# A gated cross-attention and expert block on 8 cores: a new order of the attention part, and the gates of both halves by tanh

## Chip, cores and metric

One Trainium2 chip, all 8 cores. Each core computes 4 of the 32 sequences and no core speaks to another. The metric is the device time in microseconds of one launch, which is that of the slowest core; lower is better.

## What is computed

The reference, cut to its core (x and ctx are 32 x 128 x 128, f32):

```python
q, k, v = heads(layernorm(x) @ Wq.T + bq), heads(ctx @ Wk.T + bk), heads(ctx @ Wv.T + bv)   # 16 heads of 8
scores = where(mask == 0, -1e9, q @ k.T / sqrt(8))
x = x + tanh(g_xattn) * (softmax(scores) @ v @ Wo.T + bo)
h = layernorm(x) @ Wm + bm                      # cut into 8 tokens of 16 for the experts
w = softmax(h_token @ expert_emb)               # 16 experts, the best two are kept
e_out = gelu(h_token @ W1[e] + b1[e]) @ W2[e] + b2[e]
x = x + tanh(g_ffn) * (sum of w[e] * e_out over the best two, @ Wo2 + bo2)
```

## The kernel before

A core's 4 sequences are two **halves** of 2 sequences (256 token columns). Every engine has its program written out by hand in one `build` function, and waits on counting semaphores; within an engine the order of the text is the order of the work. PE has one queue, so an instruction that waits holds everything behind it.

**Attention.** For half 0 and 1: keys (`k_proj`), the norm (`stats`, `rstd`, `norm1`), its transpose (`x_turn`), queries (`q_proj`) and values (`v_proj`). ScalarE copies them from PSUM (`keys_high`, `keys`, `x_copy`, `quads`, `queries`, `v_copy`). So that 4 heads fit one matmul, keys and queries are spread to masked copies: `k_diag` (VectorE's `diagonal`, ScalarE's `apart`) and `q_diag` (`queries_apart`, POOL, L299). Then, for each sequence b of 4:
- four *peaks* (b, i): a mask product (`peak_mask`, L937) and a bf16 key product (`peak_product`, L958) into one of two banks, and VectorE's maximum over it (`peak`, L451);
- `max_turn` (L971) and VectorE's `shift` (L456) turn the maxima into shifts; `score_masks` (L937), `scores` (L993) and `shifted` (L1003) build the shifted scores in four banks;
- ScalarE's two exponentials `exps(b, h)` (L786, 128x1024 each) end them;
- `values_sum(b)` and `weights_sum(b)` (L1012, 16 f32 matmuls each), VectorE's `denominator` (a reciprocal, L487) and `attended` (L492).
After two sequences: `attn_out` (L1035), `residual` (L497), the second norm, `x2_turn` (L912), `h_proj` (L1051), `logits` (L1059).

**Gates of a half.** The logits less their best go through an exponential (half 0, ScalarE, L865) or, in half 1, through tanh: with t = tanh(l/8), (1+t)/(1-t) = exp(l/4), and its fourth power is exp(l). VectorE does 1-t (`gate_root`), the reciprocal (`gate_over`, L572) and the product (`gate_rise`, L578); POOL squares twice (`powers`, L359). In the trace a table load stands between the last Exp and the first GELU, and none around the tanh of half 1, which runs between GELUs. VectorE finds the best two experts (ranks, ties, `chosen`), sums the exponentials (`gate_sum`), inverts the sum (`gate_inverse`, L587); the product of exponentials and picks is `kept` (L601 on VectorE for half 0). POOL scales it (`gate_shares`, L385) and cuts it into three bf16 parts (`share_parts`).

**Experts.** 32 units n, 16 for a half: `first_product(n)` (L1127, two matmuls), GELU over 128x1024 (ScalarE, L884), and after every two units `second_product` (L1144). The operand `h_stk` is h in three bf16 parts, repeated. For half 0 the parts are made by VectorE, and its first two tokens come by a short way on PE (`first_stacks`, L1102, and VectorE's `ahead_copy`, L607). All else goes out to memory and back by DMA: `h_store` three times (L252) and `h_load` once (L259). For half 1 POOL makes the parts (`h_parts(1)`, L348 to L352), and this stands in its program **behind** `gate_shares(0)` and `share_parts(0)`:

```python
            rstd(1, mv2, ve2, rs2, ln2_mv, ln2_ve, ln2_rs)
            gate_shares(0)
            share_parts(0)
            h_parts(1)
```

Unit 16, the first of half 1, waits for that load, and PE does nothing else meanwhile. Behind unit 1 PE does `attn_out(1)`, behind unit 4 `x2_turn(1)`, behind 6 `h_proj(1)`, behind 8 `logits(1)`; `GATES_AT` and `REP_AT` place the gates' transposes and repeats. At the end VectorE multiplies gates and outputs, PE sums over experts and projects, SP stores.

Warm-up matmuls on zeros (L900, L1191) stand at the start of PE's program, `WARM_UP` of them ahead of `k_proj(0)` and `WARM_ON` behind it.

Of the kernel before, what the change touches and what calls it, by code (L numbers as in the profile page):

```python
# [53 lines left out]
WARM_UP, WARM_ON = 7, 9  # L54
# [24 lines left out]
def build(nc, x0, pack_a, pack_b, pack_c, pack_d, pack_e, mask_q, mask_k, w1, out):  # L79
    with ExitStack() as stack:  # L80
# [30 lines left out]
        warm = sb("warm", [P, 512], BF16)  # L111
        tgx, tgf, spare = sb("tgx", [P, 1]), sb("tgf", [P, 1]), sb("spare", [P, 1])
# [27 lines left out]
        gates = [{n: sb(f"{n}{g}", TK) for n in ("lg", "lg_sh", "th", "ex", "tie1", "tie2", "hot1", "hot2", "lg2", "share", "share_left")} |  # L140
# [14 lines left out]
        def held(k):  # L155
# [22 lines left out]
        tanh_ready, tb_ready = sem("tanh_ready"), sem("tb_ready")  # L178
# [7 lines left out]
        xT_ps, xT_sb, q_ps, q_all, q_diag_ready = (sem(n) for n in ("xT_ps", "xT_sb", "q_ps", "q_all", "q_diag_ready"))  # L186
# [7 lines left out]
        lg_ps, lg_sb, shift_ready, ex_ready, gden_ready, grcp_ready, share_ready = (  # L194
            sem(n) for n in ("lg_ps", "lg_sb", "shift_ready", "ex_ready", "gden_ready", "grcp_ready", "share_ready"))
# [699 lines left out]
        def _(pe):  # L895
# [77 lines left out]
            def score_masks(b):  # L973
# [393 lines left out]
```

## Time and profile before

| what | us |
|---|---|
| median of 3 runs | 97.75 (97.26 to 98.17) |
| the profiled execution | 98.07 |
| its span on the slowest core, core 3 | 96.5 |
| spans of the eight cores | 94.1 to 96.5 |
| PE busy, of the span | 82.9 (86%) |
| VectorE (DVE) busy | 62.4 (65%) |
| ScalarE (ACT) busy | 61.1 (63%) |
| GpSimd (POOL) busy | 47.6 (49%) |

The span runs from the first to the last instruction of a core; 1.57 us of the profiled execution lie outside it. A timeline row gives the start, the duration, engine, line, operation, output and inputs; in brackets the idle time ahead of it on its engine and who ended it. A row of several instructions (x2, x9) gives the time from the first start to the last end.

### The profile page before, as it was taken

How to read it: one execution, taken by the hardware profiler on the slowest of the kernel's cores; microseconds unless marked ns; L12 is line 12 of the kernel's file. 1: busy time of each engine (PE TensorE's matmuls, PEld its weight loads, DVE VectorE, ACT ScalarE, POOL GpSimd, SP SyncE). 2: the span in 40 equal slices, each digit the busy share in tenths (PEclk: the TensorE clock that was granted, in tenths of full speed). 3: DMA queues.
4: the chain of work that ended last, by engine and by line, in shares of the span. 5: the costliest groups of instructions: out<-in, count | busy, mean ns of one | idle time of the engine just before them, and what ended most of it. 6: DMA issues, size and time to landing. Idle time of an engine off the chain costs nothing.

```text
span 96.5 us, 2294 instructions; the slowest of 8 cores (94.1 to 96.5 us)
## 1 busy us (share of the span) xinstructions
PE 82.9 (86%) x710; PEld 36.4 (38%) x710; DVE 62.4 (65%) x130; ACT 61.1 (63%) x88; POOL 47.6 (49%) x62
## 2 busy tenths in 40 slices
PE   3979975899899886794979499999999999999980
PEld 1233552432346733352733043213233343334470
DVE  1037465685997358707786983799969655558741
ACT  3231189895347025047398959999898999988210
POOL 6830568999895901200000408880707799753100
PEclk9999999999999999999999999999999999999999
DMA  0899991000000000000440000221400000000003
GB/s 0 287 117 278 321 315 48 0 0 3 7 3 10 7 0 0 3 7 22 141 121 1 0 7 0 82 84 25 138 0 7 0 0 0 0 3 7 0 6 102
DMA packets 4801, 5.20 MB, mean 54 GB/s; under 512 B 326, under 2 KB 4022, under 8 KB 4662
## 3 DMA queue, kind: packets, MB, share of 16 engines
q1 hardware_dynamic: 4646, 4.85, 18.0%
q10 hardware_dynamic: 144, 0.21, 0.6%
q8 instruction: 6, 0.10, 0.4%
q14 instruction: 5, 0.04, 0.1%
HBM read 3.98 MB, written 1.05 MB: 52 GB/s over the span
## 4 chain that ended last, share of the span: by engine, by line
PE 51%; DVE 14%; DMA 11%; issue 9%; POOL 6%; ACT 4%; DVEq 1%; POOLq 0%; ACTq 0%; SPq 0%
PE psum L1144 9%; PE psum L1127 8%; PE psum L1012 5%; DMA sb_a<-pack_a 4%; PE psum L937 4%; PE psum L1191 4%; DMA h_stk<-h_scr 4%; PE psum L1092 3%; PE psum L993 3%; DVE rden L487 3%; DMA h_scr<-h_part 3%; PE psum L1160 2%; PE psum L958 2%; PE psum L1035 1%; PE psum L924 1%
## 5 line engine op out<-in xcount | busy, mean ns | idle before, releaser
L884 ACT ACTIVATE hid<-psum 128x1024 f32<-128x1024 f32 x32 | 31.3, 1024 | 3.1 <-PE psum L1127 2.9
L1127 PE MATMUL psum<-h_stk,w_stk 128*128 128x512 bf16 x64 | 18.8, 381 | 0.6 <-ACT hid L884 0.3
L1144 PE MATMUL psum<-hid,sb_e 128*32 128x512 f32 x128 | 17.0, 604 | 0.0
L786 ACT ACTIVATE prob<-psum 128x1024 f32<-128x1024 f32 x8 | 7.9, 1023 | 9.6 <-PE psum L1003 9.6
L451 DVE TENSOR_REDUCE m_sb<-psum 128x4 f32<-128x512 f32 x16 | 10.6, 685 | 4.1 <-PE psum L958 4.1
L286 POOL TENSOR_SCALAR ve<-mv 128x2 f32<-128x2 f32 x4 | 0.9, 238 | 23.4 <-DVE mv L508 18.4
L378 POOL TENSOR_TENSOR w_rep<-w_rep 128x512 f32<-128x512 f32 x7 | 8.8, 1277 | 3.4 <-DVE w_rep L640 2.7
L1127 PEld LDWEIGHTS psum<-h_stk,w_stk 128*128 128x128 bf16 x64 | 4.8, 97 | 14.9 <-issue 14.3
L299 POOL TENSOR_SCALAR q_diag<-q_full,sb_a 128x256 f32<-128x256 f32 x8 | 7.3, 924 | 1.3 <-ACT q_full L770 1.3
L487 DVE RECIPROCAL rden<-psum 128x128 f32<-128x128 f32 x4 | 3.8, 958 | 5.0 <-PE psum L1012 5.0
L622 DVE TENSOR_TENSOR w_rep<-psum,prob 128x512 f32<-128x512 f32 x8 | 5.5, 688 | 2.4 <-PE psum L1092 2.4
L937 PE MATMUL psum<-mask_qb,identb 128*128 128x512 bf16 x16 | 6.1, 391 | 0.4 <-DVE m_sb L451 0.2
L958 PE MATMUL psum<-k_diag,q_quads 128*128 128x512 bf16 x16 | 6.1, 378 | 0.4 <-ACT q_quads L807 0.4
L1092 PE MATMUL psum<-gT,repb 128*128 128x256 bf16 x32 | 6.1, 272 | 0.0
L1012 PE MATMUL psum<-prob,v_blk 128*32 128x128 f32 x128 | 4.3, 275 | 1.2 <-ACT prob L786 0.7
L616 DVE TENSOR_SCALAR prob<-psum,sb_a 128x512 f32<-128x512 f32 x5 | 3.7, 743 | 1.6 <-PE psum L1144 1.6
L937 PE MATMUL psum<-mask_kb,identb 128*128 128x512 bf16 x16 | 4.3, 378 | 0.4 <-ACT prob L786 0.3
L993 PE MATMUL psum<-q_diag,k_full 32*128 32x512 f32 x32 | 4.6, 640 | 0.0
L900 PE MATMUL psum<-warm 128*128 128x512 bf16 x7 | 3.1, 625 | 1.6 <-DVE warm L649 1.6
L1092 PEld LDWEIGHTS psum<-gT,repb 128*128 128x128 bf16 x32 | 3.1, 98 | 3.9 <-issue 0.6
L807 ACT ACTIVATE q_quads<-psum,sb_a 32x256 bf16<-32x256 f32 x8 | 3.7, 464 | 1.1 <-PE psum L924 1.0
L1012 PEld LDWEIGHTS psum<-prob,v_blk 128*32 128x32 f32 x128 | 3.3, 109 | 2.7 <-issue 2.7
(142 smaller groups left out, 149.5 us busy)
## 6 DMA issues: line engine op xcount, KB each, us to landing
sb_e<-pack_e SPq DMA_DIRECT2D x1, 1032.0 KB, 11.5
w_raw<-w SPq DMA_DIRECT2D x1, 512.0 KB, 8.7
sb_d<-pack_d SPq DMA_DIRECT2D x1, 384.0 KB, 7.9
h_scr<-h_part SPq DMA_DIRECT2D x2, 192.0 KB, 2.0
h_stk<-h_scr SPq DMA_DIRECT2D x1, 384.0 KB, 3.6
h_stk<-h_scr SPq DMA_DIRECT2D x1, 288.0 KB, 2.9
mask_qi<-mask_q SPq DMA_DIRECT2D x1, 256.0 KB, 4.6
sb_c<-pack_c SPq DMA_DIRECT2D x1, 256.0 KB, 7.1
```

The lines of the kernel that those rows point to most:

```text
L299: nc.gpsimd.tensor_scalar(q_diag[:, g * SEQ:(g + 1) * SEQ, j, :], q_full[:, g, :].rearrange("p (b n) -> p b n", n=S), col(C_HEAD + j), Non ...
L378: nc.gpsimd.tensor_tensor(z[:, g, 0, f, :], z[:, g, 0, f, :], z[:, g, 1, f, :], ALU.add).then_inc(z_sum, 1)
L451: nc.vector.reduce_max(m_sb[:, b, i, 0:IN_QUAD], peak_bank[k % 2].rearrange("p (j n) -> p j n", n=S), AXX).then_inc(m_ready, 1)
L786: nc.scalar.activation(prob[:, b % PROB_BUFS, 2 * h:2 * h + 2, :].rearrange("p i n -> p (i n)"), psum[:, 2 * h:2 * h + 2, :].rearrange("p ...
L884: nc.scalar.activation(hid[:, n % HID_BUFS, :], psum[:, slot:slot + 2, :].rearrange("p k n -> p (k n)"), ACT.Gelu).then_inc(hid_sb, 1)
L937: mm(dst[:, :], identb[:, :], mask_tile[:, b, :].unsqueeze(1).broadcast_to([P, IN_QUAD, S]), start=True, stop=False, skip_group_check=True)
L958: mm(peak_bank[k % 2], q_quads[:, g, i, first:first + S], k_diag[:, b, :, :].rearrange("p j n -> p (j n)"), start=False, stop=True, skip_g ...
L993: mm(score_bank[i], k_full[rows, g, first:first + S], q_diag[rows, b, :, :].rearrange("p j n -> p (j n)"), start=False, stop=False, skip_g ...
L1012: last = mm(dst[c * 32:(c + 1) * 32, :], factor(c, j), prob[:, b % PROB_BUFS, c, j * S:(j + 1) * S], start=(j == 0), stop=(j == IN_QUAD - 1))
L1092: last = mm(rep_bank(k)[:, odd * N:(odd + 1) * N], repb[:, first:first + P], gT[:, g, pair, :], start=True, stop=True)
L1127: last = mm(bank[2 * (n % 2) + k], w1_stk[:, tile * P:(tile + 1) * P], h_stk[:, g, pair, :].rearrange("p f n -> p (f n)"), start=True, sto ...
L1144: last = mm(y_bank[k % 2][t * 32:(t + 1) * 32, :], at["w2"][:, tile * 32:(tile + 1) * 32], hid[:, slot, t % 2 * 2 * N:(t % 2 + 1) * 2 * N] ...
```

## The change

It does this:
- **Order.** PE's attention part is written in another order: values projections early, `first_product` of unit 0 ahead of `weights_sum(3)`, masks and products of peaks apart. `WARM_UP, WARM_ON` go from 7, 9 to 8, 3. ScalarE's and VectorE's attention parts are reordered to match.
- **Between engines.** VectorE takes the key mask, two of the four `k_diag` of half 1 and three of the eight `q_diag` (ScalarE one, POOL keeps four), and the addition of epsilon. POOL takes the bf16 identity, `tbo`, `tbf` and `pickb`, the last three from between VectorE's peaks. The exponent of the inverse root comes from a tile of its own and not from the packed input.
- **Gates.** Half 0 gets tanh too: `gate_root`, `gate_over`, `gate_rise` on VectorE, `powers(0)` on POOL; `kept(0)` moves from VectorE to POOL. The load of the GELU table, by a dummy activation, stands right behind the last `exps`. The copies of the logits from PSUM go (ScalarE's L862, VectorE's L727); VectorE reads the logits where they are.

```diff
-WARM_UP, WARM_ON = 7, 9
+WARM_UP, WARM_ON = 8, 3
...
+            pool.wait_ge(e_in, 16)
+            nc.gpsimd.tensor_copy(pickb[:, :], at["pick"]).then_inc(pick_ready, 1)
...
-            rstd(1, mv2, ve2, rs2, ln2_mv, ln2_ve, ln2_rs)
+            rstd(1, ve2, rs2, ln2_ve, ln2_rs)
+            powers(0)
+            kept(0)
             gate_shares(0)
             share_parts(0)
             h_parts(1)
...
+            def queries_apart(g, heads):
+
+                dve.wait_ge(q_all, g + 1)
+                for j in heads:
+                    nc.vector.tensor_scalar(q_diag[:, g * SEQ:(g + 1) * SEQ, j, :], q_full[:, g, :].rearrange("p (b n) -> p b n", n=S),
+                                            col(C_HEAD + j), None, ALU.mult).then_inc(q_diag_ready[g], 1)
...
-                dve.wait_ge((lg_sb, lg2_ready)[w - 1], g + 1)
-                nc.vector.reduce_max(t[f"best{w}"][:, :], t[("lg", "lg2")[w - 1]][:, :, :], AXX).then_inc(best_ready[w - 1], 1)
+                dve.wait_ge((lg_ps, lg2_ready)[w - 1], g + 1)
+                nc.vector.reduce_max(t[f"best{w}"][:, :], (logits_in(), t["lg2"][:, :, :])[w - 1], AXX).then_inc(best_ready[w - 1], 1)
...
             leave_out(0)
+            gate_root(0)
             peak_logit(0, 2)
-            gate_sum(0)
             second_ties(0)
             ln2(1)
+            gate_over(0)
             second_ranks(0)
-            gate_inverse(0)
+            gate_rise(0)
             top_rank(0, 2)
             chosen(0, 2)
             both(0)
-            kept(0)
+            gate_sum(0)
             biased(1)
+            gate_inverse(0)
             biased(2)
...
+            exps(0, 0)
+            exps(0, 1)
+            quads(1, (2, 3))
...
-            act.wait_ge(lg_ps, 1)
-            nc.scalar.copy(gates[0]["lg"][:, :, :].rearrange("p a e -> p (a e)"), turn_bank[:, 0:N]).then_inc(lg_sb, 1)
-
-            act.wait_ge(shift_ready, 1)
-            nc.scalar.activation(gates[0]["ex"][:, :, :], gates[0]["lg_sh"][:, :, :], ACT.Exp).then_inc(ex_ready, 1)
             nc.scalar.activation(spare[:, :], warm[:, 0:1], ACT.Gelu)
+            gates_tanh(0)
```

PE, from the second norm's transpose to the first units; L1012 before and L1021 after are the sums over `prob`, with `v_blk` the values and with `sb_d` the weights. Before:

```order
L912 MATMUL psum<-sb_b,xn 128x128 x2
L993 MATMUL psum<-q_diag,k_full 128x512 x4
L1003 MATMUL psum<-shifts,ones 128x512 x4
L1012 MATMUL psum<-prob,sb_d 32x128 x16
L1051 MATMUL psum<-xT,sb_d 128x256
L1059 MATMUL psum<-sb_e,hT 128x128 x2
L1012 MATMUL psum<-prob,v_blk 32x128 x16
L1102 MATMUL psum<-h_part,pickb 96x256 x6
L1012 MATMUL psum<-prob,sb_d 32x128 x16
L1127 MATMUL psum<-h_stk,w_stk 128x512 x4
L1035 MATMUL psum<-sb_d,attnT 128x128 x2
```

After:

```order
L920 MATMUL psum<-sb_b,xn 128x128 x2
L1021 MATMUL psum<-prob,sb_d 32x128 x16
L1060 MATMUL psum<-xT,sb_d 128x256
L1012 MATMUL psum<-shifts,ones 128x512 x4
L1068 MATMUL psum<-sb_e,hT 128x128 x2
L1112 MATMUL psum<-h_part,pickb 96x256 x6
L1021 MATMUL psum<-prob,v_blk 32x128 x16
L1137 MATMUL psum<-h_stk,w_stk 128x512 x2
L1021 MATMUL psum<-prob,sb_d 32x128 x16
L1137 MATMUL psum<-h_stk,w_stk 128x512 x2
L1044 MATMUL psum<-sb_d,attnT 128x128 x2
```

The products of unit 0 (L1137, two matmuls) now stand ahead of the last weights' sum, those of unit 1 behind it; `h_proj` (L1060) stands ahead of the last shifts.

VectorE, from the ties of the second-best expert of half 0 to its gates' sum; L441 and L453 are `norm` of half 1, L572 and L589 the reciprocal of the gates. Before:

```order
L537 TENSOR_TENSOR tie<-lg,best 128x256
L441 TENSOR_SCALAR xn<-x,mv,rs 128x128 x2
L542 TENSOR_TENSOR tie<-tie,sb_e 128x256
L587 RECIPROCAL grcp<-gden 128x16
L547 TENSOR_REDUCE top<-tie 128x16
L553 TENSOR_TENSOR hot<-tie,top 128x256
L594 TENSOR_TENSOR picked<-hot 128x256
L601 TENSOR_TENSOR share<-ex,picked 128x256
```

After:

```order
L554 TENSOR_TENSOR tie<-lg,best 128x256
L453 TENSOR_SCALAR xn<-x,mv,rs 128x128 x2
L589 RECIPROCAL ex<-ex 128x256
L559 TENSOR_TENSOR tie<-tie,sb_e 128x256
L595 SCALAR_TENSOR_TENSOR ex<-th,ex 128x256
L564 TENSOR_REDUCE top<-tie 128x16
L570 TENSOR_TENSOR hot<-tie,top 128x256
L611 TENSOR_TENSOR picked<-hot 128x256
L600 TENSOR_REDUCE gden<-ex 128x16
L626 TENSOR_SCALAR prob<-psum,sb_a 128x512
L604 RECIPROCAL grcp<-gden 128x16
L626 TENSOR_SCALAR prob<-psum,sb_a 128x512
```

The reciprocal (L589) and the rise (L595) came in; the sum (L600) and its inverse (L604) went from the middle to behind `picked`, with an expert's bias (L626) between them; `share` left.

POOL, from the inverse root of the second norm of half 1 to the parts of h. Before:

```order
L288 TENSOR_TENSOR rs<-ve,sb_a 128x2
L385 TENSOR_TENSOR share<-share,grcp 128x256
L391 CAST parts<-share 128x16x16
L393 TENSOR_TENSOR share_left<-share,parts 128x256
L395 CAST parts<-share_left 128x16x16
L397 TENSOR_TENSOR parts<-share_left,parts 128x16x16
L348 TENSOR_TENSOR h_left<-hT,h_part 128x256
L350 CAST h_part<-h_left 128x256
L352 TENSOR_TENSOR h_part<-h_left,h_part 128x256
```

After:

```order
L289 TENSOR_TENSOR rs<-ve,minus_half 128x2
L366 TENSOR_TENSOR ex<-ex 128x256 x2
L417 TENSOR_TENSOR share<-ex,picked 128x256
L392 TENSOR_TENSOR share<-share,grcp 128x256
L398 CAST parts<-share 128x16x16
L400 TENSOR_TENSOR share_left<-share,parts 128x256
L402 CAST parts<-share_left 128x16x16
L404 TENSOR_TENSOR parts<-share_left,parts 128x16x16
L355 TENSOR_TENSOR h_left<-hT,h_part 128x256
L357 CAST h_part<-h_left 128x256
L359 TENSOR_TENSOR h_part<-h_left,h_part 128x256
```

Three instructions, the two squarings (L366) and `kept` (L417), now stand ahead of the gates' scaling, and so ahead of the parts of h.

## Rows read from the trace of the kernel before

**Rows 1.** Cores: span and granted clock of two of the eight.
```profile
core 0: 94.1 us, clock 1.000
...
core 3: 96.5 us, clock 0.999
```

**Rows 2.** Busy time by stretch, core 3: PE, PEld, DVE, ACT, POOL, granted clock.
```profile
10.00:50.00 40.00, 34.09 (x398) 17.89 (x396) 26.43 (x50) 21.76 (x38) 21.14 (x23) 1.00 0.18 55
```

**Rows 3.** Timeline of ScalarE, core 3: first and last exponentials, table load, first GELU.
```profile
23.12 1.94 ACT L786 ACTIVATE prob<-psum 128x1024 f32<-128x1024 f32 x2 [1.14 <-PE psum L1003]
...
44.91 1.02 ACT L786 ACTIVATE prob<-psum 128x1024 f32<-128x1024 f32 x1
...
48.19 1.28 ACT L866 ACT_TABLE_LOAD   x1
...
49.85 1.94 ACT L884 ACTIVATE hid<-psum 128x1024 f32<-128x1024 f32 x2 [0.16 <-PE psum L1127]
```

**Rows 4.** Timeline of PE, core 3, 6 to 17 us.
```profile
6.41 4.05 PE L1191 MATMUL psum<-warm 128*128 128x512 bf16 x9
...
12.00 0.61 PE L932 MATMUL psum<-sb_b,sb_a 128*128 128x128 f32 x4
...
16.16 0.67 PE L924 MATMUL psum<-xT,sb_b 128*128 128x256 f32 x2 [1.16 <-ACT xT L774]
```

**Rows 5.** Timeline of VectorE, core 3: a peak that waited.
```profile
17.37 0.69 DVE L451 TENSOR_REDUCE m_sb<-psum 128x4 f32<-128x512 f32 x1 [1.37 <-PE psum L958]
```

**Rows 6.** Timeline of PE, core 3: last weights' sum, first units, transpose of half 1.
```profile
48.09 1.08 PE L1012 MATMUL psum<-prob,sb_d 128*32 128x128 f32 x32
49.16 1.02 PE L1127 MATMUL psum<-h_stk,w_stk 128*128 128x512 bf16 x4
...
55.51 0.41 PE L912 MATMUL psum<-sb_b,xn 128*128 128x128 f32 x2 [1.45 <-DVE xn L441]
```

**Rows 7.** Timeline of VectorE, core 3, from the second residual.
```profile
51.74 0.48 DVE L497 SCALAR_TENSOR_TENSOR x<-psum,tgx,x 128x256 f32<-128x256 f32 x1 [0.68 <-PE psum L1035]
...
54.55 0.60 DVE L441 TENSOR_SCALAR xn<-x,mv,rs 128x128 f32<-128x128 f32 x2
...
55.40 0.25 DVE L587 RECIPROCAL grcp<-gden 128x16 f32<-128x16 f32 x1
...
57.58 0.74 DVE L616 TENSOR_SCALAR prob<-psum,sb_a 128x512 f32<-128x512 f32 x1
...
65.02 1.74 DVE L572 RECIPROCAL ex<-ex 128x256 f32<-128x256 f32 x1
...
66.96 0.41 DVE L578 SCALAR_TENSOR_TENSOR ex<-th,ex 128x256 f32<-128x256 f32 x1
```

**Rows 8.** Timeline of POOL, core 3: gates' scaling, last part of h, squarings.
```profile
57.81 0.62 POOL L385 TENSOR_TENSOR share<-share,grcp 128x256 f32<-128x256 f32 x1 [3.42 <-DVE share L601]
...
62.71 0.67 POOL L352 TENSOR_TENSOR h_part<-h_left,h_part 128x256 bf16<-128x256 f32 x1
...
67.51 1.37 POOL L359 TENSOR_TENSOR ex<-ex 128x256 f32<-128x256 f32 x2 [2.70 <-DVE ex L578]
```

**Rows 9.** Timeline of SP's queue, core 3: the load of half 1.
```profile
66.00 0.33 SPq L259 DMA_DIRECT2D h_stk<-h_scr  x1
```

**Rows 10.** Timeline of PE, core 3: unit 16.
```profile
69.75 0.59 PE L1127 MATMUL psum<-h_stk,w_stk 128*128 128x512 bf16 x2 [0.17 <-DMA h_stk<-h_scr]
```

**Rows 11.** Timeline of PE, core 5: unit 16.
```profile
69.10 0.59 PE L1127 MATMUL psum<-h_stk,w_stk 128*128 128x512 bf16 x2 [0.95 <-DMA h_stk<-h_scr]
```

**Rows 12.** Timeline of VectorE, core 3: two small scalings.
```profile
15.72 0.28 DVE L669 TENSOR_SCALAR tbo<-sb_d,tgx 128x128 f32<-128x128 f32 x1
...
24.88 0.86 DVE L680 TENSOR_SCALAR tbf<-sb_e,tgf 128x128 f32<-128x128 f32 x1
```

**Rows 13.** Timeline of POOL, core 3: `q_diag` of half 0, `w_left`.
```profile
14.92 3.66 POOL L299 TENSOR_SCALAR q_diag<-q_full,sb_a 128x256 f32<-128x256 f32 x4 [1.28 <-ACT q_full L770]
...
23.53 2.13 POOL L318 TENSOR_TENSOR w_left<-w_raw,w_off 128x1024 f32<-128x1024 f32 x1
```

More of the change, by code:

```diff
@@ L139, in build @@
         TK = [P, SEQ * FH, EXPERTS]
-        gates = [{n: sb(f"{n}{g}", TK) for n in ("lg", "lg_sh", "th", "ex", "tie1", "tie2", "hot1", "hot2", "lg2", "share", "share_left")} |
+        gates = [{n: sb(f"{n}{g}", TK) for n in ("lg_sh", "th", "ex", "tie1", "tie2", "hot1", "hot2", "lg2", "share", "share_left")} |
                  {n: sb(f"{n}{g}", TK[:2]) for n in ("best1", "best2", "top1", "top2", "gden", "grcp")} |
@@ L329, in residual_bias @@
                                         bias[:, :].unsqueeze(1).broadcast_to([P, SEQ, D]), ALU.add).then_inc(done, 1)
-            for g in range(HALVES):
-                nc.gpsimd.memset(gates[g]["parts"][:, :, GATE_PARTS:GATE_SLOTS, :], 0.0).then_inc(slots_zero, 1)
             pool.wait_ge(tb_ready, 1)
@@ L337, in _ @@
             nc.gpsimd.tensor_tensor(w1_stk[:, :], w1_left[:, :], w1_off[:, :], ALU.add).then_inc(w1_ready, 1)
-            pool.wait_ge(e_in, 16)
+            rstd(0, ve2, rs2, ln2_ve, ln2_rs)
             nc.gpsimd.tensor_copy(repb[:, :], at["rep"]).then_inc(repb_ready, 1)
-            rstd(0, mv2, ve2, rs2, ln2_mv, ln2_ve, ln2_rs)
+            for g in range(HALVES):
+                nc.gpsimd.memset(gates[g]["parts"][:, :, GATE_PARTS:GATE_SLOTS, :], 0.0).then_inc(slots_zero, 1)
+            nc.gpsimd.tensor_scalar(tbf[:, :], at["bf"], tgf[:, 0:1], None, ALU.mult).then_inc(tb_ready, 1)
             ranks = at["rank"].unsqueeze(1).broadcast_to(TK)
@@ L799, in keys, with quads @@
                 with_bias(g, k_full[:, g, :], k_bank[g], k_ps, C_BK, k_all)
-            def quads(g):
+            def quads(g, which):
                 act.wait_ge(q_ps, g + 1)
                 act.wait_ge(quads_zero, 1)
-                for i in range(QUADS):
+                for i in which:
                     rows = slice(32 * i, 32 * (i + 1))
@@ L980, in score_masks @@
                     pe.wait_ge(q_all, 1)
-                for i in range(QUADS):
-                    if b > 0 and i % 2 == 0:
-                        pe.wait_ge(prob_sb, PIECES * (b - 1) + i // 2 + 1)
+                if b > 0:
+                    pe.wait_ge(prob_sb, PIECES * (b - 1) + h + 1)
+                for i in (2 * h, 2 * h + 1):
                     masked(score_bank[i], mask_kb, b)
@@ L1202, in _ @@
-            q_proj(1)
-            peaks(0, 3)
-            v_proj(1)
-            peaks(1, 0)
-            peaks(1, 1)
-            max_turn(0)
-            peaks(1, 2)
-            score_masks(0)
-            peaks(1, 3)
+            peak_product(0, 3)
+            score_masks(0, 0)
+            peak_mask(1, 0)
+            score_masks(0, 1)
+            peak_product(1, 0)
+            max_turn(0)
+            peak_mask(1, 1)
+            q_proj(1)
+            peak_product(1, 1)
+            peak_mask(1, 2)
```

236 lines of the change are left out of this document (127 added, 109 removed).

## Prediction

> **What bounds the kernel now.** I began with the cores' spans, because the slowest core sets the time: core 3 has 96.5 us, core 0 has 94.1, both at full granted clock [rows 1]. So I work on core 3. The page's slices show PE at nine tenths nearly throughout, and the chain that ended last runs mostly over PE. The timelines then cut the span in two. Up to about 49 us attention runs: PE is busy for 34.1 of the 40 us from 10 to 50 [rows 2], so about 5.9 us of idle time can be won there by a better order. The first GELU starts at 49.85, and it waited 0.16 us for PE [rows 3]; the table load at 48.19 was already over by then. From there on PE and ScalarE feed each other. One place in this second part needs a close look: unit 16, the first of half 1, starts at 69.75 after PE waited 0.17 us for the DMA that brings `h_stk` of half 1 [rows 10]; on core 5 it waited 0.95 us [rows 11]. That transfer is thus a second chain, with no slack on the slow cores. It goes from the second residual (51.74) over VectorE's gates [rows 7], POOL's scaling and parts (57.81 to 63.38) [rows 8] and the load issued at 66.00 [rows 9] to unit 16.
>
> **The attention part, step by step, on core 3.** I follow the start of the last weights' sum, 48.09 before [rows 6].
> - Head. Nine warm-up matmuls took 4.05 us, some 0.43 each, before the first transpose could run [rows 4]. Six go: 2.6 us. The four matmuls of `v_proj(0)` (0.61 at the full clock, up to twice that at half) come in: 0.9. Gain 1.7. On cores where x's norm is later than the warm-ups it is less, so the slow cores gain most.
> - To the first exponential. Nine peaks ran before the first shifts, now seven do: two reductions of 0.69 [rows 5] less, 1.4 us. The transpose of half 1 no longer stands ahead of the third peak; PE's wait of 1.16 us for its copy [rows 4], which a peak saw as 1.37 [rows 5], loses most of its price: 1.2. Together 2.6. The first `exps` move from 23.12 [rows 3] to about 18.8. The old price of `q_diag`, 3.66 us on POOL for one half [rows 13], is halved, so it does not come last.
> - From the first exponential to the last weights' sum: 25.0 us before (23.12 to 48.09). The products are the same; halves of the score masks fill waits for the exponentials, but `h_proj` and its two copies now stand ahead of the last two exponentials. I take 0.9 us of gain; its bounds are below zero by a few tenths (nothing is filled and the copies delay the exponentials) and the 5.9 us of idle time less the 2.6 above.
> - Sum 1.7 + 2.6 + 0.9 = 5.2 us.
> - Less the port. VectorE's `tbo` of 128x128 took 0.28 us, its twin `tbf` 0.86, lying within POOL's `w_left` (23.53 to 25.66) until 0.08 behind its end [rows 12, 13]. The change gives VectorE one `q_diag` that I find due at the same moment as that same `w_left`. Between nothing and the full 2.13 us I take what `tbf` lost, 0.86 - 0.28 = 0.6. Result: 4.6 us at the last weights' sum and at the second residual, which follows it by the same steps (denominator, `attended`, `attn_out`).
>
> The Trainium skill says, on SBUF — State Buffer (SBUF: two separate sides), that VectorE in its two-port modes and GpSimd share one pair of ports by an exclusive lock, and the loser waits for the whole instruction. By that rule the trace's `tbf` agrees, and the price could be up to the full length of `w_left` instead of my 0.6; the answer would then be 1.5 us worse (counted under rival 2).
>
> **The table load and the first GELU.** In the new order `exps(3, 1)` ends about 5 us earlier than 45.93, the load's 1.28 us and a tanh follow, and unit 0's products come one weights' sum earlier. In itself moving the load gains nothing on the path, because the first GELU waited for PE and not for the table; it only stays hidden. The first GELU moves further than the residual does, but unit 2 now stands behind `attn_out(1)`, which waits for VectorE's denominator, so ScalarE gives about 1.4 us of that back right away. Removing the two logits' copies shortens the way to the picks by a few tenths, which the way to the last weights' sum covers. The Trainium skill's ScalarE: Activation LUTs (What ACT_TABLE_LOAD costs) adds a drain of 1.38 us to each switch of set. Here Exp ends at 48.18 and the load starts at 48.19, so no such time shows, and I leave it out.
>
> **The gates of half 0, from the second residual R.** Before, POOL's scaling started at R + 6.07 (57.81 - 51.74) [rows 7, 8]. After: the norm of half 1 still ends at R + 3.4, since `gate_root` comes in where `gate_sum` goes out and POOL's inverse root is hidden either way. Behind it: the reciprocal 1.74, less 0.1 of overlap [rows 7]; ranks 0.4; the rise 0.4 [rows 7]: R + 5.9. POOL's two squarings take 1.37 [rows 8] with a start of 0.2: R + 7.5. VectorE sums, 0.5: R + 8.0. The expert's bias stands between the sum and its inverse: 0.65; the inverse 0.25 [rows 7]: R + 8.9. `kept` on POOL lies beside this. The scaling starts at R + 9.0, so **2.9 us later against R**. Everything POOL does next is as before, 5.6 us to the last part of h (57.81 to 63.38), then the stores, the load, and unit 16: 6.4 us from 63.38 to 69.75 on core 3 [rows 8, 10]. The projection that feeds the parts is ready well before, so nothing else comes last. POOL's queue holds `h_parts(1)` behind all this, and PE's holds every further matmul behind unit 16.
>
> **Sum.** Unit 16 starts 4.6 - 2.9 = 1.7 us earlier, at about 68.0, though PE could have started it near 65: it will wait some 3 us for the load. From unit 16 to the end PE was busy without a break and the products are the same: 26.75 us as before. Half 1's own gates are not late, since they come from logits that moved forward by more. So the span of 96.5 becomes 94.8, and the profiled execution's 98.07 becomes 96.4. The median of the runs lies 0.3 below that execution: 97.75 - 1.7 = **96.0 us**.
>
> **Rivals.**
> 1. *The gates' chain does not bind.* If POOL gets the inverse early, or the DMA trip is short, unit 16 starts when PE is ready. For it speaks that cores differ (core 5's wait against core 3's [rows 10, 11]); against it, the slow ones are those that count. Then the gain is 4.6 less the 1.4 given back behind unit 1, so 3.2: 94.5 us.
> 2. *The new order gives little.* PE has five places in which it may now wait for VectorE, which got three `q_diag` and a mask; if half of the idle time I claim (2.6 + 0.9, half 1.75) stays, the gain of 4.6 becomes 2.9, and the gates eat it: 97.7 us, no change. The full port wait of 2.13 us instead of 0.6 does nearly the same: 97.5 us; I count it here, at 0.06 of this rival's chance. For it speaks that the first PE waits are for ScalarE's copies [rows 4], a chain that no order removes; against it, the 5.9 us of idle time [rows 2].
> 3. *PE's clock falls while it waits for unit 16.* Place: the 3 us of idle time in front of unit 16. On core 3 the warm-ups were at 0.43 us per 512 columns, the 1.2 GHz level, from 6.41 until the end of that row [rows 4], though PE had worked since 1.6 with one short break; a product of the same width ends in half of that later (0.59 for two [rows 10]). A drop for as long as that row, 4.05 us and the 0.8 before it, costs half, 2.4 us, on top of 96.0: 98.4. With core 5's longer DMA wait (0.95 - 0.17 = 0.8) it is 99.2, slower than before. It decides from the point at which the wait gets long enough for the clock to drop; no wait of PE in this trace is longer than 1.45 us once the clock is up [rows 6], so the rows cannot tell.
> 4. *The change does not do what it says:* the table load or the tanh is what unit 0's GELU waits for. The tanh needs the shifted logits, which are due before `ahead_copy`; if late by its own length the price is 0.4 to 0.5 us: 96.5, within the forecast's own range.
>
> **How the numbers follow.** The forecast with rival 4 gets 0.54 (own range 95.2 to 96.8), rival 1 0.18, rival 2 0.17, rival 3 0.11. A measurement of this kernel tells about 1%, or 1 us, from no change. Faster by more, below 96.8: nearly all of the forecast and rival 1, 0.70. Within 1%: rival 2, a little of the forecast and half of rival 3, 0.22. Slower, above 98.7: the rest of rival 3, 0.08. The range takes rival 1's side to 94.2 and rival 2's to 98.0, leaving out rival 3 and a port wait of full length together with rival 2.
>
> **What would show each step.** Right: the first `exps` near 18.8; the second residual 4 to 5 us earlier; POOL's scaling about 9.0 us behind the residual; a wait of PE for the `h_stk` load in front of unit 16 of 2 to 4 us; no wait of the first GELU for the table. Wrong: no wait at unit 16 (rival 1), a residual less than 3.5 us earlier (rival 2), products of 512 columns at 0.43 us behind unit 16 (rival 3).

## The result, and the profile after

The changed kernel took **99.78 us** (median of 4 runs, 99.37 to 99.97) against 97.92 of the kernel before in the same comparison: a ratio of 1.020, 95% interval 1.012 to 1.027. So it is slower; whether by more than 2% the interval does not tell. The forecast was 96.0 (94.2 to 98.0), faster. It missed in sign, and the measured time lies outside its range.

The cores of the changed kernel, slowest execution of one profile:

```profile
core 0: 95.2 us, clock 1.000
...
core 2: 97.8 us, clock 0.965
core 3: 96.7 us, clock 0.982
...
core 7: 97.8 us, clock 0.965
```

Before, the eight spans went from 94.1 to 96.5 with every granted clock near 1 on the cores shown [rows 1]. Now the cores with a full clock lie at 95.2 to 95.7, and the slow ones are those with a low mean clock. ScalarE's timeline on core 0, which kept its clock:

```profile
18.67 1.94 ACT L793 ACTIVATE prob<-psum 128x1024 f32<-128x1024 f32 x2 [0.91 <-PE psum L1012]
...
40.14 1.94 ACT L793 ACTIVATE prob<-psum 128x1024 f32<-128x1024 f32 x2
42.09 1.28 ACT L873 ACT_TABLE_LOAD   x1
...
44.58 1.02 ACT L892 ACTIVATE hid<-psum 128x1024 f32<-128x1024 f32 x1 [0.69 <-PE psum L1137]
```

The first exponentials come at 18.67 (forecast 18.8), the last start at 40.14, the table load stands right behind them, and the first GELU at 44.58 waits for PE, not for the table. The gates' chain on core 0, VectorE first (`q_diag`, second residual, `gate_rise`), then POOL (squarings, scaling, last part of h), then PE at unit 16:

```profile
24.09 1.51 DVE L488 TENSOR_SCALAR q_diag<-q_full,sb_a 128x256 f32<-128x256 f32 x1
...
48.07 0.48 DVE L516 SCALAR_TENSOR_TENSOR x<-psum,tgx,x 128x256 f32<-128x256 f32 x1 [0.69 <-PE psum L1044]
...
53.50 0.41 DVE L595 SCALAR_TENSOR_TENSOR ex<-th,ex 128x256 f32<-128x256 f32 x1
```

```profile
54.06 1.37 POOL L366 TENSOR_TENSOR ex<-ex 128x256 f32<-128x256 f32 x2 [3.49 <-DVE ex L595]
...
57.06 0.62 POOL L392 TENSOR_TENSOR share<-share,grcp 128x256 f32<-128x256 f32 x1 [0.48 <-DVE grcp L604]
...
61.90 0.67 POOL L359 TENSOR_TENSOR h_part<-h_left,h_part 128x256 bf16<-128x256 f32 x1
```

```profile
68.38 0.59 PE L1137 MATMUL psum<-h_stk,w_stk 128*128 128x512 bf16 x2 [1.92 <-DMA h_stk<-h_scr]
```

The second residual stands at 48.07, the scaling at 57.06: **R + 9.0, as forecast**. Unit 16 starts at 68.38 (forecast 68.0) behind a wait of 1.92 us for the load of `h_stk`; the eight cores waited 1.82 to 2.35 us there. In the kernel before it was 0.17 on core 3 and 0.95 on core 5 [rows 10, 11].

Now a slow core, core 2. First PE by stretch of time: the length of the stretch, PE's busy time in it, the number of its instructions, its granted clock, and the DMA engines' share and GB/s. Then the rows of PE on both sides of the first fall:

```profile
42.00:44.00 2.00, 2.00 (x29) 0.50 0.21 64
44.00:46.00 2.00, 2.00 (x36) 0.64 0.50 147
46.00:48.00 2.00, 1.14 (x26) 1.00 0.00 0
68.00:70.00 2.00, 0.56 (x2) 0.83 0.14 26
70.00:72.00 2.00, 2.00 (x8) 0.50 0.00 0
```

```profile
40.19 0.68 PE L1068 MATMUL psum<-sb_e,hT 128*128 128x128 f32 x4 [0.96 <-ACT hT L858]
41.65 1.14 PE L1112 MATMUL psum<-h_part,pickb 128*96 128x256 bf16 x6 [0.77 <-DVE h_part L494]
42.72 1.94 PE L1021 MATMUL psum<-prob,v_blk 128*32 128x128 f32 x32
44.59 1.00 PE L1137 MATMUL psum<-h_stk,w_stk 128*128 128x512 bf16 x2
```

The clock goes to 0.50, the 1.2 GHz level, twice: behind the waits of 0.96 us for `hT` and 0.77 for h's low part, and again behind the wait in front of unit 16. The values' sum at 42.72 takes 1.94 us where core 0 needs 1.08 for the same 32 matmuls. Behind unit 16 two products of 512 columns take 1.01 instead of 0.59:

```profile
69.44 1.01 PE L1137 MATMUL psum<-h_stk,w_stk 128*128 128x512 bf16 x2 [1.87 <-DMA h_stk<-h_scr]
```

Cores 2 and 7 fell in both places, cores 3, 5 and 6 behind unit 16 alone, cores 0, 1 and 4 in none. A fall was already in the trace of before, on a core that the prediction never opened. Core 7 of the **kernel before**, by stretch, and its PE rows:

```profile
44.00:46.00 2.00, 2.00 (x35) 0.54 0.33 98
46.00:48.00 2.00, 2.00 (x33) 0.61 0.46 136
```

```profile
42.95 0.68 PE L1059 MATMUL psum<-sb_e,hT 128*128 128x128 f32 x4 [1.29 <-ACT hT L846]
43.86 1.72 PE L1012 MATMUL psum<-prob,v_blk 128*32 128x128 f32 x32 [0.23 <-issue]
```

A wait of 1.29 us, and the clock at 0.54 and 0.61 behind it.

### The profile page after: what moved, and what is told of

The parts are those of the page before. It is cut to its first block, busy times and chain, and to the rows that moved or that the text cites. A ratio compares the mean times of both kernels' runs of the same rounds, so it can differ in the third digit from the quotient of the medians.

```text
span 97.8 us, 2306 instructions; the slowest of 8 cores (95.2 to 97.8 us)
## 1 busy us (share of the span) xinstructions
PE 83.2 (85%) x705; PEld 36.3 (37%) x705; DVE 65.7 (67%) x137; ACT 60.7 (62%) x86; POOL 45.1 (46%) x61
## 4 chain that ended last, share of the span: by engine, by line
PE 52%; DVE 15%; DMA 12%; issue 8%; POOL 6%; ACT 2%; SPq 1%; DVEq 1%; POOLq 0%; ACTq 0%
PE psum L1137 10%; PE psum L1154 10%; PE psum L1021 8%; DMA sb_c<-pack_c 7%; PE psum L945 6%; PE psum L1002 4%; DMA h_stk<-h_scr 4%; PE psum L1101 4%; PE psum L966 3%; DVE rden L506 2%; PE psum L1170 2%; DVE ex L589 2%; DMA h_scr<-h_part 2%; DVE m_sb L463 1%; DVE xn L453 1%
## 5 line engine op out<-in xcount | busy, mean ns | idle before, releaser
L1137 PE MATMUL psum<-h_stk,w_stk 128*128 128x512 bf16 x64 | 19.9, 400 | 2.3 <-DMA h_stk<-h_scr 1.9
L1154 PE MATMUL psum<-hid,sb_e 128*32 128x512 f32 x128 | 17.6, 623 | 0.0
L289 POOL TENSOR_TENSOR rs<-ve,minus_half 128x2 f32<-128x2 f32 x4 | 2.9, 733 | 22.3 <-DVE ve L448 22.3
L1137 PEld LDWEIGHTS psum<-h_stk,w_stk 128*128 128x128 bf16 x64 | 4.9, 99 | 17.2 <-issue 16.5
L1101 PE MATMUL psum<-gT,repb 128*128 128x256 bf16 x32 | 6.6, 291 | 0.3 <-DVE gT L621 0.3
L1021 PE MATMUL psum<-prob,v_blk 128*32 128x128 f32 x128 | 5.2, 312 | 0.4 <-issue 0.2
L945 PE MATMUL psum<-mask_kb,identb 128*128 128x512 bf16 x16 | 4.8, 379 | 0.5 <-ACT prob L793 0.3
L1021 PE MATMUL psum<-prob,sb_d 128*32 128x128 f32 x128 | 4.6, 287 | 0.0
L300 POOL TENSOR_SCALAR q_diag<-q_full,sb_a 128x256 f32<-128x256 f32 x4 | 3.7, 939 | 1.8 <-ACT q_full L777 1.8
L1021 PEld LDWEIGHTS psum<-prob,v_blk 128*32 128x32 f32 x128 | 3.9, 124 | 1.7 <-issue 1.6
```

The lines of the kernel that those rows point to most:

```text
L945: mm(dst[:, :], identb[:, :], mask_tile[:, b, :].unsqueeze(1).broadcast_to([P, IN_QUAD, S]), start=True, stop=False, skip_group_check=True)
L1021: last = mm(dst[c * 32:(c + 1) * 32, :], factor(c, j), prob[:, b % PROB_BUFS, c, j * S:(j + 1) * S], start=(j == 0), stop=(j == IN_QUAD - 1))
L1101: last = mm(rep_bank(k)[:, odd * N:(odd + 1) * N], repb[:, first:first + P], gT[:, g, pair, :], start=True, stop=True)
L1137: last = mm(bank[2 * (n % 2) + k], w1_stk[:, tile * P:(tile + 1) * P], h_stk[:, g, pair, :].rearrange("p f n -> p (f n)"), start=True, sto ...
L1154: last = mm(y_bank[k % 2][t * 32:(t + 1) * 32, :], at["w2"][:, tile * 32:(tile + 1) * 32], hid[:, slot, t % 2 * 2 * N:(t % 2 + 1) * 2 * N] ...
```

## Experiments

All times are medians of repeated runs; each kernel ran beside the kernel before on the same chip, whose median lay at 97.5 to 98.0, and ratios are to it. The chip changed from one group of experiments to the next, and the kernel before moved by up to 0.5 us with it, so a difference between two groups is good to some tenths of a us only. Diffs are cut to the core; I write `warm x4` in the text for four matmuls of 512 columns on the zeros of the warm-up, whose result nobody reads.

### Which part costs: gates or order

`e1_exp_gates`: the changed kernel, half 0's gates by the exponential again (`kept(0)` on VectorE).

```diff
-            nc.scalar.activation(spare[:, :], warm[:, 0:1], ACT.Gelu)
-            gates_tanh(0)
+            act.wait_ge(shift_ready, 1)
+            nc.scalar.activation(gates[0]["ex"]..., gates[0]["lg_sh"]..., ACT.Exp).then_inc(ex_ready, 1)
+            nc.scalar.activation(spare[:, :], warm[:, 0:1], ACT.Gelu)
```

> The changed kernel with half 0's gates by the exponential again, as before the change (table load behind that exponential, no squarings, kept on VectorE). Theory A (the longer gate chain makes PE wait 1.8 to 2.35 us for unit 16, and that wait also drops the clock on some cores): POOL's scaling comes back to about 6.1 us behind the second residual, the wait at unit 16 falls under 0.5 us, no half clock behind it; about 2 us for the wait and up to 1.5 for the clock: 96.5 to 97.5 us. Theory B (the new order of attention alone is what costs): the time stays at 99 to 100 us and the wait at unit 16 is no part of it.

`e2_tanh_alone`: the kernel before with the tanh gates, the reverse edit (the logits' copies from PSUM stay).

> The kernel before with nothing but half 0's gates by tanh (powers and kept on POOL, table load early), the old order of attention. Theory A: the scaling moves from 6.1 to 9.0 us behind the residual; unit 16 is late by 2.9 us less what the faster cores had spare (0 to 1.5), and a clock drop adds up to 1.5 on some: 100 to 101.5 us. Theory B (order guilty, gates harmless): 97.5 to 98.5 us.

`e3_h_first`: the changed kernel with one line moved on POOL.

```diff
+            h_parts(1)
             gate_shares(0)
             share_parts(0)
-            h_parts(1)
```

> The changed kernel with one line moved on POOL: the parts of h of half 1 ahead of the scaling and the parts of the gates of half 0. Theory A: the last part of h ends about 3.7 us earlier, the wait at unit 16 goes, and with it the half clock behind it: 96.5 to 97.5 us, with the gates' transpose of half 0 as the next thing that could be late (parts ready near 62, wanted near 62). Theory B: no change, 99 to 100 us.

`e4_fill16`: the changed kernel, warm x8 ahead of unit 16, where PE waits.

> The changed kernel with 8 warm-up matmuls of 512 columns on zeros (1.7 us at the full clock) in front of unit 16, while PE waits for the load. They take no time that isn't waited. Theory A with the clock as a part of the cost: granted clock stays 1.0 behind unit 16 on all cores, the slowest cores gain up to 1.5 us: 98.3 to 99.0 us; the wait itself stays. If the clock drop there does not come from this wait, 99.5 to 100 us and the drop still shows.

Measured: e1 **96.11** (ratio 0.987, 0.983 to 0.990), e2 **99.72** (1.019, 1.012 to 1.026), e3 **95.98** (0.984, 0.981 to 0.987), e4 **98.36** (1.009, 1.006 to 1.012). All four are on theory A's side, but e1 and e3 lie below its ranges (from 96.5) and e2 below its own (from 100). The tanh gates alone make the kernel before 1.9 us slower, as much as the whole change does; without them the new order is 1.3 us faster (both by the ratio); and the loss can be had back by keeping tanh and moving one line. POOL on core 3 of e3: squarings, last part of h, scaling.

```profile
53.86 1.37 POOL L366 TENSOR_TENSOR ex<-ex 128x256 f32<-128x256 f32 x2 [3.48 <-DVE ex L595]
...
57.69 0.68 POOL L359 TENSOR_TENSOR h_part<-h_left,h_part 128x256 bf16<-128x256 f32 x1
58.33 0.80 POOL L392 TENSOR_TENSOR share<-share,grcp 128x256 f32<-128x256 f32 x1
```

The last part of h starts at 57.69 instead of 61.9, the scaling is later and nobody misses it; PE no longer waits for the load. It is thus not the tanh that costs but what is queued behind its chain on POOL. In e4 the wait for the load stays, but the clock behind unit 16 no longer falls. Core 7 of e4 by stretch:

```profile
42.00:44.00 2.00, 2.00 (x18) 0.50 0.33 98
44.00:46.00 2.00, 2.00 (x37) 0.70 0.54 143
...
70.00:72.00 2.00, 1.86 (x16) 1.00 0.00 0
```

The first fall, at 42 to 46 us, is untouched (five cores had it in this profile): this core's span is 97.0, core 0's, at a full clock, 94.8.

### The clock, place by place

`e7_fill41`: the changed kernel with warm matmuls in the first of these places; `e8_fill_both` adds those of e4; `e9_h_first_fill41` is e3 with those of e7; `e5_before_h_first` is the kernel before with the line of e3 moved.

```diff
+            for _ in range(4):
+                mm(bank[6], warm[:, 0:P], warm[:, :], start=True, stop=True)
             logits(0)
+            for _ in range(3):
+                mm(bank[6], warm[:, 0:P], warm[:, :], start=True, stop=True)
             first_stacks()
```

> The kernel before, with only the parts of h of half 1 put ahead of the gates of half 0 in POOL's order. Theory (the gates' chain to unit 16 was just level with PE in the kernel before, waits of 0.17 to 0.95 us on most cores): the waits for h_stk at unit 16 go, the time falls by 0.2 to 0.9 us, 96.6 to 97.3. Rival (the slow order is what held the kernel before back, and the chain to unit 16 had slack on the cores that count): no change, 97.3 to 97.7. Either way it says how much of the 1.5 us that this edit brings to the changed kernel over the kernel before is owed to the edit alone and how much to the new order.

> The changed kernel, with four warm matmuls of 512 columns ahead of the logits of half 0 and three ahead of the first stacks, which PE runs while it waits 0.96 us for hT and 0.77 us for the low part of h. Theory (PE's granted clock falls behind this idle time on some cores, and that costs about 1.1 us there): the granted clock stays at 1.00 from 40 to 48 us on all cores, the second residual comes within 0.3 us on all cores, and the time falls by about 0.8 us to 98.3 to 98.8; the drop behind unit 16 stays. Rival (the drop is of the chip's own making and not owed to idle time): the drop is seen again on two or more cores and the time stays at 99.3 to 99.9.

> The changed kernel with both sets of warm matmuls: seven in the idle time around the logits of half 0 and eight ahead of unit 16. Theory (the two clock drops together are most of what the changed kernel loses on its slow cores): every core keeps a mean clock above 0.995, spans of 94.8 to 95.6, time 96.7 to 97.3, so that without the drops the change would be level with the kernel before or 0.5 us faster. Rival (lateness of the gates' chain alone explains the loss): time stays above 98.2, since the wait for h_stk is still there.

> The kernel with the parts of h of half 1 ahead of the gates on POOL (95.98 us) and the seven warm matmuls around the logits of half 0. Theory: its remaining drops at 42 to 46 us (three cores, spans 93.9 to 94.4 against 93.1 elsewhere) go, time 94.7 to 95.3. Rival: the drops stay or move to another place, 95.7 to 96.2.

Measured: e5 **96.89** (0.994, 0.989 to 0.999), e7 **98.62** (1.013, 1.009 to 1.018), e8 **97.21** (0.997, 0.994 to 1.000), e9 **94.77** (0.973, 0.967 to 0.979). Filling the first place gives 1.2 us back (99.78 to 98.62), filling unit 16's 1.4 (99.78 to 98.36), both 2.6. By the ratios to the kernel before, which take the chip out, it is 0.6, 1.0 and 2.2, each good to about 0.8; that the two prices add up is thus not shown. The four executions of the changed kernel say it core by core, without a second chip: cores with a mean clock of 0.995 or more, no fall, have spans of 94.9 to 95.7; cores near 0.98, one fall in the profile, 96.2 to 97.0; cores near 0.965, two falls, 97.8 to 98.3. One fall is thus about 1.3 us and two about 2.7.

The ten executions of e5 are of two kinds: 96.24 to 96.53 in the five in which no core fell, 97.25 to 97.77 in the five in which one or two did. So a fall cost the old order about 1.3 us, and 96.89 is a mixture of both.

In e8 two cores still had a mean clock of 0.982, so the expectation of a full clock everywhere missed. Core 2 of e8:

```profile
42.00:46.00 4.00, 3.83 (x74) 1.00 0.42 120
...
52.00:54.00 2.00, 2.00 (x12) 0.71 0.03 8
54.00:56.00 2.00, 2.00 (x9) 0.50 0.00 0
...
66.00:74.00 8.00, 8.00 (x52) 1.00 0.15 39
```

The fall had moved to 52 to 56 us, behind a wait of 1.72 us for `xn` ahead of `x2_turn(1)` (1.45 before [rows 6]). The warm matmuls keep the clock up in their own places only.

### The attention part

On the base of e9, four single edits (`e13` on the kernel before). `e10_tail` puts `shifted(3)` ahead of `weights_sum(2)` and `h_proj(0)` on PE and `exps(3, 0)` ahead of the split of h on ScalarE, as before. `e11_warm9` sets `WARM_ON` to 9. `e12_port` gives VectorE's one `q_diag` of half 1 to ScalarE. `e13_before_fill` is e5 with warm x6 ahead of `logits(0)`.

> The kernel with h_parts first and seven warm matmuls (94.77 us), with one piece of the new order undone: on PE shifted(3) stands ahead of weights_sum(2) and h_proj(0) again, on ScalarE exps(3, 0) ahead of the split of h. Theory (the two copies and h_proj ahead of the last exponentials are where the third term of the attention gain was lost, 33.09 to 40.25 before against 32.10 to 40.14 after): exps(3, 0) starts 1.5 to 2 us earlier and the second residual 0.5 us or more, time 94.0 to 94.4. Rival (from the split on, the way to the second residual runs over h's low part and the first stacks, which PE has ahead of values_sum(3), so the exponentials have slack): exps(3, 0) starts 1.5 to 2 us earlier and yet the residual comes 0 to 0.5 us later, time 94.7 to 95.3.

> The same base (94.77 us) with nine warm matmuls ahead of the first transpose again instead of three. Theory (the head term of the prediction, 2.6 us for six matmuls at 0.43): the first exponentials move from 18.7 to 20.5 or later, time 96.5 to 97.5. Rival (x's norm is nearly as late as the ninth matmul, or the clock rises earlier for the extra work and gives it back): the first exponentials move by less than 1 us, time 94.8 to 95.7.

> The same base (94.77 us), with VectorE's one q_diag of half 1 (24.09 us, 1.51 us long beside POOL's w_left from 23.31 to 25.45) given to ScalarE. Theory (the port's price of 0.6 us in the prediction): the second residual 0.4 to 0.8 us earlier, time 94.0 to 94.4. Rival (the stretched instruction lies beside waits of PE that have other causes): residual within 0.2 us, time 94.6 to 94.9, or 0.1 to 0.3 us more since ScalarE's exponentials of sequence 1 start later.

> The kernel before with the parts of h of half 1 first on POOL and six warm matmuls ahead of the logits of half 0, where PE waits 1.29 us. In the kernel before one core of eight showed the granted clock at 0.54 and 0.61 from 44 to 48 us. Theory (that drop was already part of the time before): no core drops there, time 95.9 to 96.4 against 96.89 without the warm matmuls, and 1.2 to 1.6 us above the changed kernel with the same two edits (94.77): that difference is the new order with the tanh gates off the path. Rival (the slow core of the kernel before is slow by its late first exponentials, 23.12 against 20.7 to 21.3): time stays at 96.6 to 97.2.

Measured: e10 **95.38**, e11 **95.98**, e12 **94.86**, e13 **96.63**. Falls at 52 to 56 us, the place still unfilled, blur the first three: the executions in which no core fell took 94.97 and 95.01 (e10), 95.59 (e11), and 94.70, 94.80 and 94.92 (e12), against 94.77 for e9, which had none in any.

*e10.* ScalarE on core 0: the two exponentials of sequence 3, with the split of h between them.

```profile
37.88 1.02 ACT L793 ACTIVATE prob<-psum 128x1024 f32<-128x1024 f32 x1
39.42 0.47 ACT L777 ACTIVATE h_part<-psum,sb_a 128x256 bf16<-128x256 f32 x1 [0.51 <-PE psum L1060]
...
40.15 1.02 ACT L793 ACTIVATE prob<-psum 128x1024 f32<-128x1024 f32 x1
```

They start 2.3 us earlier, at 37.88 instead of 40.14, and yet the second residual comes at 48.17 instead of 48.08. The theory falls, the rival holds: the exponentials had slack. *e11.* PE on core 0, the nine warm-ups and the first transpose:

```profile
5.77 2.11 PE L1201 MATMUL psum<-warm 128*128 128x512 bf16 x9
...
8.16 0.38 PE L920 MATMUL psum<-sb_b,xn 128*128 128x128 f32 x2
```

Nine take 2.11 us here, at the full clock, and the transpose stands at 8.16 instead of 7.96. By core, the first exponentials moved by -0.2 to +0.9 us; the two that are latest, at 19.7, belong to the cores whose nine took 2.8. The median fits neither expectation (95.7 at most, or 96.5 at least). The execution without a fall took 0.8 us more than e9. So the six warm-ups are worth up to 0.9 us, on the cores where they are slow, and not the 2.6 of the prediction.

*e12.* The residual on core 0 is at 47.89, 0.2 from the base, and the time is the same: the rival. The 1.51 us of `q_diag` were not on the way to the residual.

*e13.* 96.63 is at the edge of the rival's range (96.6 to 97.2, theory to 96.4), but no core fell in any of its ten executions, as the theory has it. Together with e5's five (96.24 to 96.53), 96.2 to 96.6 is what the old order with this line moved costs without a fall. The rival may be true as well: two of the ten (97.51 and 98.01) had a single long core at a full clock, as core 3 was in the kernel before.

Then, in place of more single guesses, `e14_sums_first`: e10 with `values_sum(3)` ahead of the first stacks and `weights_sum(3)` ahead of `first_product(0)`, and without the three warm matmuls ahead of the stacks.

```diff
-            first_stacks()
             values_sum(3)
-            first_product(0)
+            first_stacks()
             weights_sum(3)
+            first_product(0)
```

> The kernel of e10_tail (exponentials of sequence 3 ahead of the split of h, 95.38 us), with both sums of sequence 3 ahead of first_product(0) and the values' sum ahead of the first stacks, as in the kernel before, and only the four warm matmuls ahead of the logits. Theory (the first stacks, which wait for the low part of h, are what held the sums of sequence 3): values_sum(3) starts at 41.8 instead of 42.9, the second residual 0.7 to 1.2 us earlier than 48.2, the first GELU 0.3 to 0.6 us later, time 94.4 to 95.2. Rival (the sums only change places with the stacks, and the later first GELU costs as much): time 95.2 to 96.0.

**95.88** (95.00 in the one execution without a fall): the rival, by the residual, which did not move. PE and VectorE on core 0 of e14:

```profile
42.25 1.08 PE L1021 MATMUL psum<-prob,v_blk 128*32 128x128 f32 x32 [0.76 <-DVE attnT L511]
```

```profile
41.82 0.28 DVE L511 TENSOR_TENSOR attnT<-psum,rden 128x128 f32<-128x128 f32 x1
...
45.75 0.95 DVE L506 RECIPROCAL rden<-psum 128x128 f32<-128x128 f32 x1
...
48.18 0.48 DVE L516 SCALAR_TENSOR_TENSOR x<-psum,tgx,x 128x256 f32<-128x256 f32 x1 [0.68 <-PE psum L1044]
```

The values' sum starts at 42.25, and waits for `attended(2)` (41.82), which VectorE does behind the three steps that split h; the residual stays at 48.18. From `h_proj` on, ScalarE's split, VectorE's parts, `attended(2)` and the two sums are one chain, and by these rows that chain, not the exponentials, holds the second residual in the new order. The last weights' sum did come 0.4 us earlier than in e9 (44.05 against 44.42), but VectorE's denominator started at 45.75 with no wait of its own, behind `ahead_copy` and two ranking steps: its queue took the gain back. No experiment made the residual earlier, so this cause is read from the rows and not shown.

### All places filled

`e15_exp_fill`: e9 with the exponential gates. `e16_fill_all`: e9 with warm x4 ahead of `attn_out(1)` and warm x6 ahead of `x2_turn(1)`. `e17_exp_fill_all`: e16 with the exponential gates. `e18_after_fill_all`: the changed kernel, its own order on POOL, with all four sets.

> The kernel with h_parts first and seven warm matmuls (94.77 us), with the gates of half 0 by the exponential again. Theory (with h_parts ahead of them the gates' longer chain is off the path and tanh costs nothing): 94.4 to 95.0. Rival (tanh still costs on VectorE or POOL, where it adds instructions): 93.8 to 94.3.

> The same base (94.77 us), with four more warm matmuls ahead of attn_out(1), where PE waits 1.17 us, and six ahead of the transpose of half 1, where it waits 1.88. Theory (these waits, the second above all, are further places of drops: 52 to 56 us showed 0.63 to 0.72 on single cores in three runs): every core keeps 0.995 or more in the profile, time 94.5 to 94.8 with a narrower spread, all runs below 95.0. Rival (the warm matmuls themselves delay attn_out or the transpose): 94.9 to 95.5.

> The kernel of e16_fill_all (94.88 us), with the gates of half 0 by the exponential again. Theory (off the path, tanh costs nothing, and e15 was slow by its clock drops alone): 94.7 to 95.0, every core above 0.995. Rival A (tanh still costs by its added instructions): 94.0 to 94.5. Rival B (the exponential version is slower for a reason of its own): 95.3 to 96.1.

> The changed kernel with its own order on POOL and warm matmuls in all four places where PE waits (7, 4, 6 and 8). Theory: every core above 0.995, spans of 94.9 to 95.5, time 96.6 to 97.0, so the wait for h_stk alone costs 1.7 to 2.1 us over e16's 94.88. Rival (part of e8's 97.21 was not the drops at 52 to 56 but the work added): 97.2 or more.

Measured: e15 **96.05**, e16 **94.88** (94.81 to 94.99; ratio 0.971, 0.965 to 0.977), e17 **94.73** (0.973, 0.969 to 0.976), e18 **97.23** (97.10 to 97.36; 0.997, 0.994 to 0.999). e15 fits neither expectation: three of its cores fell at 52 to 56, where PE waited 1.84 to 1.99 us for `xn` against 1.72 in e9. e16 kept the clock, but lies just above its theory's range (94.5 to 94.8) and is no faster than e9, which had no fall to lose. With every place filled the same gates as in e15 give 94.73, so **off the path tanh costs nothing** that can be told (94.88 against 94.73). Cores of e16, then of e18:

```profile
core 0: 93.3 us, clock 1.000
...
core 7: 93.1 us, clock 0.996
```

```profile
core 1: 95.6 us, clock 1.000
...
core 7: 95.6 us, clock 1.000
```

Both keep the clock. What is left between them, 97.23 - 94.88 = **2.35 us** (2.5 by the ratios), is the late load of `h_stk`. e18 met its rival's bound (97.2), so of e8's 97.21 next to nothing was the falls at 52 to 56, while in e15 they cost over a microsecond. The traces say why, with R the start of the second residual. On core 2 of e8, which fell, PE reached the warm matmuls ahead of unit 16 at R + 19.3, on core 0, which did not, at R + 18.3; but POOL's last part of h started at R + 13.8 on both. So the load was no later, and most of what PE lost came out of its wait for it. In e15 no wait stands there, and the last part of h itself moved: R + 11.2 on core 4, which fell, and R + 9.8 on core 5.

## Why the prediction was wrong, step by step

Above the 94.88 that the new order gives with both costs gone, 99.78 - 97.23 = **2.55 us** are the clock and 97.23 - 94.88 = **2.35** the load at unit 16 (2.3 and 2.5 by the ratios). The kernel before has falls of its own in its 97.92, so against it the loss is 1.9.

- **"Gates of half 0, from the second residual": right up to the scaling.** R + 9.0 forecast, 9.0 measured. That unit 16 stands at 68.38 against 68.0 is in part luck, as two errors nearly cancel: the residual came 0.9 later than forecast (48.07 against 51.74 - 4.6 = 47.14), and the way from it to unit 16 was 20.3 us instead of 20.9. PE's wait there was 1.9 us and not 3.
- **"First GELU and table load": right.** No wait for the table. The Trainium skill's ScalarE: Activation LUTs (What ACT_TABLE_LOAD costs) has a drain with each switch; the load starts at 42.09 where Exp ends at 42.08, so the trace again shows none, and the trace decides.
- **The clock (rival 3) had a chance of 0.11, and it came.** This is the failed step: the sum gave the clock nothing, on the sentence "the rows cannot tell". They could: core 7 of before falls to 0.54 behind a wait of 1.29 us. I had read the clock on cores 0 and 3 alone. The longest wait was not 1.45 us either: cores 0 to 2 of before waited 1.60 for `xn` and kept their clock, so the length of one wait does not decide alone. I also gave rival 3 one place and a price of 2.4 us; it has three places, and one fall costs about 1.3. That 2.4 is near the 2.55 of all together is luck.
- **The attention gain was mis-sized: 4.6 us forecast at the second residual, 1.3 on core 0 (49.35 to 48.07), 3.6 on core 3.** I had taken core 3 as the kernel, but its first exponentials at 23.12 [rows 3] were an accident of that execution: the other seven had 20.7 to 21.3, and in two more profiles on the old order, e2 and e5, no core was later than 21.4. The second residual and the gates' scaling of core 0 before, which stand at 48.07 and 57.06 after:

```profile
49.35 0.48 DVE L497 SCALAR_TENSOR_TENSOR x<-psum,tgx,x 128x256 f32<-128x256 f32 x1 [0.68 <-PE psum L1035]
```

```profile
55.42 0.62 POOL L385 TENSOR_TENSOR share<-share,grcp 128x256 f32<-128x256 f32 x1 [3.42 <-DVE share L601]
```

  Term by term: *the head's 1.7* was core 3's warm-ups at the half clock [rows 4]. On core 6 of the kernel before the same nine took 2.11 us, and PE then waited for the norm:

```profile
5.98 2.11 PE L1191 MATMUL psum<-warm 128*128 128x512 bf16 x9
8.60 0.41 PE L912 MATMUL psum<-sb_b,xn 128*128 128x128 f32 x2 [0.51 <-DVE xn L441]
```

  *The 2.6 to the first exponentials* was right in kind: on core 0 they moved by 2.05 (20.72 to 18.67). *The 0.9 from there to the last weights' sum* had the wrong sign: on core 0 the gap went from 25.0 (20.72 to 45.70) to 25.7 (18.67 to 44.41). The rows of e10 and e14 point to the chain through the split of h as the cause. *The port's 0.6* was nothing on the path (e12): VectorE's `q_diag` at 24.09 did take 1.51 us, ending 0.15 behind POOL's `w_left` (23.31 to 25.45), but the residual did not wait for it. By the Trainium skill's SBUF — State Buffer (SBUF: two separate sides) an exclusive lock on a shared pair of ports makes the later of the two wait for the whole instruction, and the trace agrees: the 1.51 us end with `w_left`.
- **The sum.** 97.75 - 1.7 subtracts core 3's gain from a median over executions in which another core, or none, was late. On core 0 the residual gained 1.3 and the gates took 2.9; unit 16, for which PE had not waited before, moved from 67.48 to 68.38, and the span grew from 94.1 to 95.2 at a full clock. With every place filled but the load still late, that is about level with the kernel before, falls of its own included (e18: 97.23 against 97.56), not 1.7 us faster. With the load and the falls out of both, the new order is worth 1.9 us: 96.63 (e13) against 94.73 (e17), the gates by the exponential in both.

The best version is the new order with `h_parts(1)` first on POOL and warm matmuls at the waits: 94.7 to 94.9 us with either kind of gates, 3% below the kernel before.

## What to carry to other kernels

When a change makes one chain longer, look at what is queued behind it on the same engine before anything else: here one moved line was worth 3.8 us (99.78 to 95.98), and the arithmetic, once off the path, nothing that could be told. Read the granted clock of *every* core in the profile of before, behind every wait of PE of a microsecond or so; here a drop on one core of eight was the forecast of more of them. And never take the slowest core's milestones as those of the kernel without holding them against the other cores' first.

## Not expected of the hardware

Behind waits as short as 0.96 and 0.77 us in a row PE's granted clock fell to 0.50 for some 3 us, on some cores and not on others with the same rows (core 2 fell behind the pair above; core 0, with these rows, did not):

```profile
40.60 0.68 PE L1068 MATMUL psum<-sb_e,hT 128*128 128x128 f32 x4 [0.96 <-ACT hT L858]
42.06 0.83 PE L1112 MATMUL psum<-h_part,pickb 128*96 128x256 bf16 x6 [0.77 <-DVE h_part L494]
42.81 1.08 PE L1021 MATMUL psum<-prob,v_blk 128*32 128x128 f32 x32
```

Matmuls on zeros in the wait kept it up: with all places filled no core fell in any execution of e16, e17 and e18. Where only some waits were filled, the falls of the profiles were found at unfilled ones (42 to 46, 52 to 58, 68 to 74 us). What decides which core falls stays open.
